# Attention maxima over zero-padded full-height queries, and scores issued in pairs

## What was changed

A second copy of the queries, `QZ`, is made in both attentions. It has a place for each of the four heads, in which only that head's 24 rows hold queries and all other rows are zero. GpSimd clears it once and then, for each step from the second on, copies the four heads into it. The matmul of a maximum multiplies all 128 rows of `QZ` and of the keys, instead of the head's own 24 rows; the other heads' keys meet zeros. The first step's maxima keep the 24 rows. The scores keep their 26 rows, but the maximum's pieces are now issued ahead of every second score only, twice as many at a time, so that two scores on different rows follow each other. GpSimd's quantising of the last layer's weights, which ran in one go in the first attention, is now cut into pieces that run between the copies.

```diff
@@ class Attend @@
+        A.QZ = sb("QZ", [P, 2, GRP, CH], F32R)
...
@@ pe_ring @@
-                rows = slice(32 * j, 32 * j + STACK)
+                if n == 0:
+                    rows = slice(32 * j, 32 * j + STACK)
+                    queries = A.QS[rows, g, A.q_cols(qb, qt)]
+                else:
+                    rows = slice(0, P)
+                    queries = A.QZ[:, n % 2, j, qt * P:(qt + 1) * P]
                 if u == 0:
                     pe.wait_ge(stacked, stacks_of(qb, g))
+                    if n > 0:
+                        pe.wait_ge(A.apart, GRP * n)
                 free(at)
                 for k in range(A.pieces(u)):
                     w = min(CH, width - k * CH)
                     last = k == A.pieces(u) - 1
-                    mm = pe.matmul(A.pM[at % 2][:, k, 0:w], A.QS[rows, g, A.q_cols(qb, qt)],
+                    mm = pe.matmul(A.pM[at % 2][:, k, 0:w], queries,
                                    A.KS[rows, min(g, A.kgroups - 1), k * CH:k * CH + w], start=True, stop=not (last and A.causal))
@@ pe_steps @@
         def beside(k):
-            for _ in range(per_tile * (k + 1) // GRP - per_tile * k // GRP):
-                next(ring, None)
+            if k % 2 == 0:
+                for _ in range(per_tile * (k + 2) // GRP - per_tile * k // GRP):
+                    next(ring, None)
@@ new in class Attend @@
+    def pool_clear(A, pool):
+        pool.memset(A.QZ[:, :, :, :].bitcast(F32), 0.0).then_inc(A.zeros_set, 1)
+        pool.wait_ge(A.zeros_set, 1)
+
+    def pool_apart(A, pool, n, stacked, stacks_of):
+        qb, g = A.steps[n]
+        pool.wait_ge(stacked, stacks_of(qb, g))
+        if n > 2:
+            pool.wait_ge(A.ring_read, A.at_of["max", n - 2, len(A.units) - 1] + 1)
+        for j in range(GRP):
+            rows = slice(32 * j, 32 * j + STACK)
+            pool.tensor_copy(A.QZ[rows, n % 2, j], A.QS[rows, g, A.q_cols(qb)]).then_inc(A.apart, 1)
+        pool.wait_ge(A.apart, GRP * n)
@@ full_attention, gpsimd (the quantiser yields ahead of each comparison) @@
-            Q.pool(pool)
+            pool.wait_ge(neg_cleared, 1)
+            A.pool_clear(pool)
+            of_weights = Q.pool(pool)
+            for n in range(1, len(A.steps)):
+                A.pool_apart(pool, n, stacked, stacks_of)
+                for _ in range(GUEST_STEPS if n > 1 else 0):
+                    next(of_weights, None)
+            for _ in of_weights:
+                pass
@@ multi_query_attention, gpsimd @@
+            A.pool_clear(pool)
             pool.wait_ge(mask_loaded, 16)
...
             pool.wait_ge(own_ready, 1)
+            for n in range(1, len(A.steps)):
+                A.pool_apart(pool, n, stacked, lambda qb, g: 3 + g)
```

More of the change, by code:

```diff
@@ L33 @@
 SELS = 6
+GUEST_STEPS = 3
 NEG = -1.0e30
@@ L112, in __init__ @@
         A.ring_filled, A.ring_read, A.hi_ready, A.neg_ready = (sem(n) for n in ("ring_f", "ring_r", "hi_r", "neg_r"))
+        A.zeros_set, A.apart = sem("zeros_set"), sem("apart")
         A.scores, A.exps, A.pv_done, A.z_copied, A.dinv_ready = (sem(n) for n in ("scores", "exps", "pv_done", "z_cop", "dinv_r"))
@@ L610, in pool @@
             pool.tensor_tensor(blocks(Q.unit[:, :]), blocks(Q.sign[:, i]), of_block, ALU.mult).then_inc(Q.unit_r, 1)
+            pool.wait_ge(Q.unit_r, i + 1)
             pool.tensor_scalar(Q.steps[:, :], Q.mag[:, i], BOUND_4, 2.0, ALU.is_gt, ALU.mult).then_inc(Q.sums, 1)
@@ L615, in pool @@
                     pool.wait_ge(Q.sums, n)
+                    yield
                     pool.tensor_scalar(Q.passed[:, :], Q.mag[:, i], bound, None, ALU.is_gt).then_inc(Q.compared, 1)
@@ L624, in pool @@
             pool.wait_ge(Q.sums, FP4_SUMS * (i + 1))
-            pool.wait_ge(Q.unit_r, i + 1)
             pool.tensor_tensor(Q.deq[:, i], Q.steps[:, :], Q.unit[:, :], ALU.mult).then_inc(Q.done, 1)
```

## The program it belongs to

```python
x = x + L0_attn(layernorm(x))   # changed stage: 16 heads of 8, 1024 queries x 1024 keys, full softmax
x = x + L0_ffn(layernorm(x))    # six layers of local attention (windows of 32) and MLP: untouched
x = x + L1_attn(layernorm(x))   # changed stage: 16 query heads of 8, one shared key/value head, causal
x = x + L1_ffn(layernorm(x))    # FP4 MLP: untouched

# L0_attn, after q and k are RMS-normalised per head
attn = softmax(einsum('bqhd,bkhd->bhqk', q, k), axis=-1)
z = einsum('bhqk,bkhd->bqhd', attn, v)
# L1_attn: the same with scale 1/sqrt(8), a causal mask, and k, v without a head axis
```

## Where the time went without the edit

| What | Value |
|---|---|
| median of 3 executions | 1648.69 us |
| profiled execution, time / span | 1649.27 us / 1647.5 us |
| TensorE busy | 1475.6 us (90%) |
| VectorE busy | 1182.0 us (72%) |
| ScalarE busy | 957.8 us (58%) |
| GpSimd busy | 832.0 us (50%) |
| granted TensorE clock, mean of this core | 0.796 |

### Its profile

The page is one execution under the profiler, slowest core; times in us unless marked ns, Lnnn a source line. Parts: engine busy times, 40 slices in busy tenths (PEclk is TensorE's granted clock), DMA queues, the critical chain, the costliest instruction groups (busy, mean ns, idle before and its releaser), DMA issues. The chain is left out here.

```text
span 1647.5 us, 32142 instructions; the slowest of 8 cores (1632.6 to 1647.5 us)
## 1 busy us (share of the span) xinstructions
PE 1475.6 (90%) x12213; PEld 932.2 (57%) x12213; DVE 1182.0 (72%) x1780; ACT 957.8 (58%) x1797; POOL 832.0 (50%) x432
## 2 busy tenths in 40 slices
PE   6999999975789999999999999999999879999964
PEld 5433333223667777777777777777777644434432
DVE  3855555317999999999999999999999624222125
ACT  4454445433677777777777777777777522222312
POOL 1570000026887788888878887888777210000001
PEclk8555555556999999999999999999999965555555
DMA  2000000023355445444534464444443300000000
GB/s 52 1 1 0 1 0 1 1 63 98 70 107 118 91 91 118 99 104 103 112 86 94 104 126 100 92 117 85 94 98 78 65 20 0 1 1 0 0 0 7
DMA packets 222888, 98.86 MB, mean 60 GB/s; under 512 B 206560, under 2 KB 209248, under 8 KB 222608
## 3 DMA queue, kind: packets, MB, share of 16 engines
q1 hardware_dynamic: 222112, 96.02, 27.1%
q0 software_dynamic: 192, 0.59, 0.2%
q10 hardware_dynamic: 432, 0.20, 0.0%
HBM read 71.21 MB, written 25.56 MB: 59 GB/s over the span
## 5 line engine op out<-in xcount | busy, mean ns | idle before, releaser
L268 ACT ACTIVATE att_PT<-att_pS 128x512 f32<-128x512 f32 (+3 forms) x384 | 191.0, 545 | 305.1 <-PE att_pS L242 154.5
L281 DVE TENSOR_REDUCE att_neg_wide<-att_pM 128x1 f32<-128x1024 f32 (+3 forms) x192 | 205.3, 1089 | 215.4 <-PE att_pM L180 110.7
L1484 POOL TENSOR_TENSOR lt_rn<-lt_ssg,lt_mhalf 128x16 f32<-128x16 f32 x96 | 279.2, 2908 | 26.4 <-DVE lt_ssg L1584 21.0
L1492 POOL TENSOR_TENSOR lw_rot_c<-lw_qn,lt_tab_g 128x1024 f32<-128x1024 f32 x96 | 228.5, 2380 | 83.3 <-DVE lw_qn L1591 71.2
L239 PE MATMUL att_pS<-att_QS,att_KS 26*128 26x512 f32 (+3 forms) x384 | 194.7, 710 | 6.4 <-ACT att_PT L268 6.4
L177 PE MATMUL att_pM<-att_KS,att_QS 24*128 24x512 f32 (+1 forms) x352 | 190.0, 677 | 9.2 <-DVE att_neg_wide L281 7.0
L1591 DVE TENSOR_TENSOR lw_qn<-lt_raw,lt_rn 128x1024 f32<-128x1024 f32 x96 | 189.7, 1977 | 7.9 <-POOL lt_rn L1484 7.7
L227 PE MATMUL att_pZ<-att_PT,att_VS 128*32 128x512 f32 (+3 forms) x768 | 162.4, 953 | 0.0
L1162 PE MATMUL lt_pP<-lw_w_hi,lt_x_hi 128*128 128x512 f32 x288 | 144.5, 502 | 17.5 <-ACT lt_sq L1342 7.7
L1340 ACT ACTIVATE lt_raw<-lt_pP 128x512 f32<-128x512 f32 x192 | 117.2, 611 | 59.5 <-PE lt_pP L1164 55.6
L177 PEld LDWEIGHTS att_pM<-att_KS,att_QS 24*128 24x128 f32 x352 | 82.6, 298 | 121.9 <-DVE att_neg_wide L281 85.3
(11 more groups left out here) (294 smaller groups left out, 2944.3 us busy)
## 6 DMA issues: line engine op xcount, KB each, us to landing
lw_v_blk<-lt_v SPq DMA_DIRECT2D x384, 128.0 KB, 3.9
lt_v<-lt_v_sb SPq DMA_DIRECT2D x48, 512.0 KB, 4.7
lw_stage<-l_wqkv SPq DMA_DIRECT2D x30, 256.0 KB, 3.6
lw_w_o<-l_wo SPq DMA_DIRECT2D x6, 512.0 KB, 5.0
lw_w<-l_w SPq DMA_DIRECT2D x6, 341.0 KB, 4.6
lw_w<-l_w SPq DMA_DIRECT2D x6, 192.0 KB, 5.1
lw_qn<-l_wqkv SPq DMA_DIRECT2D x4, 256.0 KB, 3.4
lw_rotary<-c_rotary SPq DMA_DIRECT2D x1, 1024.0 KB, 8.6
```

The costliest lines, as they stand in the source:

```text
L268: act.activation(A.PT[:, GRP * (i % 2) + h, c0:CH], A.pS[s % 3][:, c0:CH], ACT.Exp).then_inc(A.exps, 1)
L281: dve.tensor_reduce(heads[:, n % 2, qt, j, STACK:STACK + 1], A.pM[at % 2][:, :, :].rearrange("p k n -> p (k n)")[:, 0:width], AX.X, ALU.ma ...
L1484: pool.tensor_tensor(rn[:, side], ssg[:, side], mhalf[:, :].to_broadcast([P, LH]), ALU.pow).then_inc(rn_ready, 1)
L1492: pool.tensor_tensor(rot_c[:, side], qn[:, side], bcast_mid(tab_g[:, 0, side, :], LH), ALU.mult).then_inc(rot_c_ready, 1)
```

## Forecast, written ahead of the run

The prediction took both attentions to be bound by TensorE at its lower clock. From 1649 us it took 55 for the first attention and 20 for the causal one, giving 1574 us, with a range of 1510 to 1635 us.

## Measured

New time over old: 0.974, so faster.

The changed kernel takes 1607.5 us in the median against 1650.28 us before; the ratio is 0.974, with a 95% interval of 0.9696 to 0.9784. So it is faster by 2.6%, some 43 us. (These medians hold a disturbed execution each; the ratio leaves such executions out.)

What follows compares the result with a forecast made beforehand.

Steps and rivals of the forecast that it cites:

- both terms of its sum: The savings forecast for the two attentions: 55 us in the first and 20 us in the causal one.
- the prediction's first step: TensorE in both attentions: the granted clock follows how much of the array works, not how long the engine does.
- The first attention was to give 55 us: First attention: seven of eight steps get full-height maxima, 63 us less if the clock holds, counted as 55.
- Two terms of that sum: First attention: seven steps of about 35 us each, falling to 26 us with the clock up.
- The causal attention was to give 20 us: Causal attention: three of four steps, about 44 us each, could fall by 18 us each, 54 in all; counted 20.
- The way to the slower side: Both attentions: clock stays low, maxima no longer overlap scores, 4 us a step, about 1690 us; slower by over 0.5%: 0.14.
- GpSimd's copies off the path: GpSimd in the attentions: its copies of the queries fit in its idle time; no cost was put in the sum.

## Afterwards

### Why the prediction was right in direction, and where it missed in size

The kernel before spends both attentions on a TensorE that is all but never idle and runs at 1.2 GHz, half its clock. The change makes the matmuls of the row maxima full-height: 128 rows, most of them zeros, instead of 24. In the first attention the granted clock went from 0.53 to 1.00, and seven steps that took 248.6 us take 206.8. That is the main cause of the measured 43 us (ratio 0.974). The prediction said 75 us less, 1574 us, with a range of 1510 to 1635; 1607.5 us lies in the range, but both terms of its sum were too large.

**The clock follows how much of the array works, not how busy the engine is.** This was the prediction's first step, and it held. It was read from one place in the trace before: the clock rose only behind 3.43 us of 128-row matmuls and fell behind narrow ones. With the full height taken back and everything else of the change kept, the clock was 0.55 and the kernel 0.8% slower than before. With 64 rows in the same order, and the same times between instructions at the low clock, it was 0.60 and the kernel 3.3% slower. TensorE's busy time even points the other way: with four maxima and then four scores it idled for a fifth of the time (busy 143.08 of 180 us) at 0.93, and with full-height maxima between single scores it was busy for all 180 us at 0.52.

The Trainium skill, "TensorE: Matmul & The Clock Gate", Part 1, ties the gate to how busy the engine has been recently. The trace here differs if busy is read as occupied in time: TensorE was busy for 58.62 of 60 us at 0.53 and for 58.45 of 60 us at 1.00. The measurement decides, and the rows in use have to be counted as well.

**The first attention was to give 55 us; it gave 41.8.** Two terms of that sum were mis-sized. A step at the full clock was put at 26 us instead of 35, from the floors of VectorE and ScalarE and a wait for the turn. It takes 28.7 us, and TensorE, busy for 97% of it, is still what the others wait for: a key tile takes 3.33 us there, 0.66 us for each pair of maxima, 0.43 and 0.58 us for the pairs of scores, 1.0 for the mix. The prediction gave TensorE no floor at the full clock. And the first of the seven steps took 33.3 us, against 31.1 in the kernel before, as the clock rose only some 22 us into it.

**The causal attention was to give 20 us; it gave 4.8.** The prediction said that the clock might rise only now and then. After the change it did not rise on any core: 0.50. The steps were also taken for shorter than they are, 44 us against 51 to 54. Each narrow score has a short mask matmul behind it, so pairs cannot form. With the masks left out two of three steps still ran at 0.50 and the third at 0.78; what else holds the clock down there stays open. The 4.8 us that came have no share of the clock; full-height maxima gave 6.1 us there also when issued between single scores, and 64 rows cost 4.0. A plain reading is that a full-height maximum and its full-height mask follow each other without a change, which no run isolates. The traces fit it: from the start of a causal maximum to the start of what follows its mask it is 1.05 us in the kernel before, and 0.66 and 0.95 us for a pair of full-height ones.

**The way to the slower side was real, and larger than was said.** The prediction priced lost overlap at 4 us a step and 1690 us in all if the clock stayed low. With 64 rows the order is the same and a step at the low clock takes 45 us instead of 35.5, 1700.95 us in all. That this is near 1690 is partly luck: the clock rose for one step, and the causal attention lost 4.0 us where 4 us a step make 12. Where the full-height maxima alternate with single scores it is 52 to 65 us a step and 1809.11 us in all. The price left out the open weight load at each change of height: 0.28 to 0.29 us that start only with their own matmul. How much of the 10 us a step it makes up is not parted from the lost overlap. Where they alternate, the maxima and the scores start 0.72 us apart, each of them, while two of one kind in a row take 1.15 (full height) or 0.73 (two groups of rows). The Trainium skill, same page, Part 3, "The mechanism", says that a weight load is pulled ahead of running matmuls when its row group does not conflict with theirs, or when it goes to the background weight buffer. The trace agrees for a narrow load behind a full-height matmul, which conflicts and stayed open. Of two full-height matmuls in a row the second load was mostly hidden although the rows are the same (1.15 us is less than twice 0.72); the trace does not show which buffer it went to.

So the two parts of the change are worth something only together. Pairs alone: 1.0082 of the time before. Full height alone: 1.0985. Both: 0.974. Their product would be 1.108; the order is what lets the full height pull the clock up.

**GpSimd's copies off the path.** That held: 607 ns each, four a step, in an engine that waited 69.2 us for the maxima of earlier steps between 100 and 280 us.

### What to carry to other kernels

When TensorE is busy throughout and the granted clock is at half, look at how many rows its matmuls use, and count padding them with zeros as a way to buy clock. Price it twice: what a step takes at the full clock with TensorE's own floor in the sum, and what it takes if the clock does not rise, since the lost overlap of row groups and the open weight loads are paid in full then. Put matmuls of one height next to each other, as far as the PSUM banks of the consumers allow: with four scores in a row over three banks ScalarE's Exp held TensorE up, and the kernel was no faster than before.

### What was not expected of the hardware

- Alternating 128-row and 26-row matmuls of 512 columns start 0.72 us apart at the low clock, so a key tile of eight of them and a mix takes 7.65 us; the same matmuls in pairs take 5.55 us.
- Halving the rows from 128 to 64, with nothing else touched, moved the clock between 100 and 280 us from 0.98 to 0.60 and the kernel from 0.974 to 1.0327 of the time before.
- The short mask matmuls of the causal attention are dear: a mask behind a score lasts 287 ns, one behind a maximum 437 ns, some 16 us a step in all. Without them, which also lets the scores form pairs, a step at the unchanged clock of 0.50 fell from 49 to 52 us to 32 to 34.
- With four maxima and then four scores TensorE idled for a fifth of the time at a clock of 0.93; with the same matmuls alternating one by one it was busy throughout at 0.52 (100 to 280 us in both).
